# Attention plus experts on one core: another order of TensorE's work inside a unit

## The diff under test

In a step, TensorE runs the first two sets of scores one after the other, then the values pass, the third set, the query projection, transposes 0 and 1, the value projection, the key projection, and transposes 2, 3 and 4. ScalarE's and VectorE's lists are put in an order to match. No operation is added or removed; `inverse` of the third set moves from the next step into its own.

```diff
 # ScalarE
             def step(u, k, scores=True, turns=True, more=True):
                 kp = (k - 1) % ROUND
+                if scores:
+                    for n in range(2):
+                        for h in range(2):
+                            exps(u, k, n, h)
+                    exps(u, k, 2, 0)
                 if more:
                     high_queries_of(u + 1, 1 - k % 2)
                 if scores:
-                    exps(u, k, 0, 0)
-                    exps(u, k, 0, 1)
+                    exps(u, k, 2, 1)
                 if turns:
                     turned(u - 1, kp, 1)
                 if more:
+                    values(u + 1, (k + 1) % ROUND)
                     high_keys(u + 1, 1 - k % 2)
-                if scores:
-                    exps(u, k, 1, 0)
                 if turns:
                     turned(u - 1, kp, 3)
-                if scores:
-                    exps(u, k, 1, 1)
-                if more:
-                    values(u + 1, (k + 1) % ROUND)
-                if scores:
-                    exps(u, k, 2, 0)
-                    exps(u, k, 2, 1)
 # VectorE
                 if scores:
                     minima(u, k, 0)
+                    minima(u, k, 1)
+                    inverse(u, i, 0)
+                if old:
+                    keep(u - 2, 2 * (r if k >= 2 else r - 1) + ko % 2, ko // 2)
+                if scores:
+                    minima(u, k, 2)
+                    inverse(u, i, 1)
+                if turns:
+                    turned(u - 1, kp, 0)
                 if more:
                     low_queries_of(u + 1, 1 - i)
+                if scores:
+                    inverse(u, i, 2)
                 if turns:
-                    inverse(u - 1, 1 - i, 2)
-                if old:
-                    keep(u - 2, 2 * (r if k >= 2 else r - 1) + ko % 2, ko // 2)
-                if turns:
-                    turned(u - 1, kp, 0)
-                if scores:
-                    minima(u, k, 1)
+                    turned(u - 1, kp, 2)
                 if more:
                     low_keys(u + 1, 1 - i)
-                if turns:
-                    turned(u - 1, kp, 2)
-                if scores:
-                    minima(u, k, 2)
-                    inverse(u, i, 0)
-                    inverse(u, i, 1)
                 if turns:
                     turned(u - 1, kp, 4)
 # TensorE
                     scores_of(u, k, 0)
-                if more:
-                    if kn == 0:
-                        pe.wait_ge(d_wqk, 16 * rn)
-                    project_q(kn)
+                    if not isinstance(u, int) or u > 0:
+                        pe.wait_ge(a_e, 6 * u)
+                    scores_of(u, k, 1)
                 if old:
                     pe.wait_ge(a_v, u + 1 if scores else u)
                     pe.wait_ge(v_c, 3 * (u - 1))
                     pe.wait_ge(a_c, 2 * (u - 1))
                     pv(ko)
+                if scores:
+                    pe.wait_ge(a_e, 6 * u + 2)
+                    scores_of(u, k, 2)
+                if more:
+                    if kn == 0:
+                        pe.wait_ge(d_wqk, 16 * rn)
+                    project_q(kn)
                 if turns:
                     pe.wait_ge(g_n, 3 * (u - 1) + 1)
                     turn(u - 1, kp, 0)
                     turn(u - 1, kp, 1)
-                if scores:
-                    if not isinstance(u, int) or u > 0:
-                        pe.wait_ge(a_e, 6 * u)
-                    scores_of(u, k, 1)
                 if more:
+                    if kn == 0:
+                        pe.wait_ge(d_wv, 16 * rn)
+                    if old:
+                        pe.wait_ge(v_n, u - 1)
+                    else:
+                        pe.wait_ge(a_v, u + 1)
+                    project_v(kn)
                     pe.wait_ge(v_q, u + 2)
                     project_k(kn)
                 if turns:
...
                     turn(u - 1, kp, 2)
                     pe.wait_ge(a_c, 2 * (u - 1) + 1)
                     turn(u - 1, kp, 3)
-                if scores:
-                    pe.wait_ge(a_e, 6 * u + 2)
-                    scores_of(u, k, 2)
-                if more:
-                    if kn == 0:
-                        pe.wait_ge(d_wv, 16 * rn)
-                    if old:
-                        pe.wait_ge(v_n, u - 1)
-                    else:
-                        pe.wait_ge(a_v, u + 1)
-                    project_v(kn)
-                if turns:
                     pe.wait_ge(g_n, 3 * (u - 1) + 3)
                     pe.wait_ge(v_c, 3 * (u - 1) + 2)
                     turn(u - 1, kp, 4)
```

## What the kernel has to compute

```python
xn = _layernorm(x)
latent_kv = xn @ w_kv_down
k, v = split(latent_kv @ w_kv_up)          # 16 heads of 64
q = xn @ w_q
att = einsum('bqhd,bkhd->bhqk', q, k) * 64 ** -0.5
att = softmax(where(causal, att, -inf), axis=-1)
y = einsum('bhqk,bkhd->bqhd', att, v)
attn = y.reshape(4, 512, 1024) @ w_out
return x + attn + experts(xn)               # the top-1 expert of each token
```

## Baseline

| what | value |
|---|---|
| time, median of 3 runs | 416.55 us (415.74 to 419.19) |
| the profiled execution's own time | 416.56 us |
| its span | 414.7 us |
| TensorE busy | 387.1 us (93%) |
| VectorE busy | 317.6 us (77%) |
| GpSimd busy | 293.8 us (71%) |
| ScalarE busy | 266.6 us (64%) |
| TensorE busy between 60 and 330 us | 266.20 of 270 us, at the full granted clock |
| chain that ended last, TensorE's share | 65% |

### Its profile

The page is one execution under the profiler, slowest core; times in us unless marked ns, Lnnn a source line. Parts: engine busy times, 40 slices in busy tenths (PEclk is TensorE's granted clock), DMA queues, the critical chain, the costliest instruction groups (busy, mean ns, idle before and its releaser), DMA issues.

```text
span 414.7 us, 8509 instructions
## 1 busy us (share of the span) xinstructions
PE 387.1 (93%) x2572; PEld 261.9 (63%) x2572; DVE 317.6 (77%) x1040; ACT 266.6 (64%) x787; POOL 293.8 (71%) x288
## 2 busy tenths in 40 slices
PE   1896999999999999999999999999999997799996
PEld 0484666666666666666666666666666664545674
DVE  5948888998777777777777777777777777375893
ACT  1717585777666666666666666666666666374882
POOL 2103888788888888888888888888888888821441
PEclk9968999999999999999999999999999999999999
DMA  8100000002000000020000000300000000300011
GB/s 239 48 2 1 0 2 2 0 2 77 2 2 1 2 0 3 2 76 0 1 0 0 1 0 2 126 0 1 0 0 1 0 2 1 104 0 2 0 51 51
DMA packets 11301, 8.31 MB, mean 20 GB/s; under 512 B 1506, under 2 KB 9860, under 8 KB 11268
## 3 DMA queue, kind: packets, MB, share of 16 engines
q1 hardware_dynamic: 11124, 7.88, 6.2%
q10 hardware_dynamic: 144, 0.07, 0.1%
HBM read 4.54 MB, written 1.05 MB: 13 GB/s over the span
## 4 chain that ended last, share of the span: by engine, by line
PE 65%; ACT 16%; issue 7%; DVE 5%; POOL 4%; DMA 2%; SPq 0%; DVEq 0%; ACTq 0%; POOLq 0%
PE by L783 16%; PE s L766 14%; ACT PR L377 11%; PE pt L774 8%; PE bx L739 6%; PE bx L745 6%; POOL PR L296 4%; ACT PT L386 3%; PE pt L903 3%; PE pt L909 2%; PE pt L904 2%; DVE s L569 2%; DMA yT<-in_L_attn_w_kv_up_dram 2%; PE s L877 1%; PE s L726 1%
## 5 line engine op out<-in xcount | busy, mean ns | idle before, releaser
L296 POOL TENSOR_SCALAR PR<-PR,rden 128x512 f32<-128x512 f32 (+3 forms) x256 | 273.7, 1091 | 67.0 <-DVE rden L576 67.0
L569 DVE CUSTOM_DVE_ANT_0 s<-s,pos_qk 128x512 f32<-128x512 f32 (+3 forms) x256 | 119.4, 518 | 32.4 <-PE s L766 27.1
L377 ACT ACTIVATE PR<-s,mn 128x512 f32<-128x512 f32 (+3 forms) x256 | 134.8, 547 | 11.0 <-DVE mn L569 11.0
L774 PE MATMUL pt<-ident,PR 128*128 128x128 f32 x640 | 88.6, 277 | 6.4 <-POOL PR L296 5.9
L774 PEld LDWEIGHTS pt<-ident,PR 128*128 128x128 f32 x640 | 68.8, 141 | 23.5 <-POOL PR L296 14.1
L783 PE MATMUL by<-PT,VS 128*64 128x256 f32 (+3 forms) x512 | 76.0, 439 | 1.2 <-issue 1.2
L582 DVE COPY PT<-pt 128x256 f32<-128x256 f32 (+3 forms) x160 | 69.7, 469 | 5.0 <-PE pt L774 4.8
L386 ACT ACTIVATE PT<-pt 128x512 f32<-128x512 f32 (+2 forms) x96 | 40.5, 464 | 41.5 <-PE pt L774 41.5
L783 PEld LDWEIGHTS by<-PT,VS 128*64 128x64 f32 x512 | 34.1, 136 | 47.2 <-issue 42.5
L377 ACT ACTIVATION_READ_ACCUMULATOR PR<-s,mn 128x1 f32 x256 | 58.0, 227 | 0.0
L766 PE MATMUL s<-KH,QH 64*128 64x512 f32 (+3 forms) x256 | 50.2, 388 | 5.7 <-ACT PR L377 2.6
(11 more groups left out here) (180 smaller groups left out, 486.9 us busy)
## 6 DMA issues: line engine op xcount, KB each, us to landing
w_qk<-w_later SPq DMA_DIRECT2D x3, 512.0 KB, 3.1
yT<-in_L_attn_x_dram SPq DMA_DIRECT2D x4, 256.0 KB, 3.9
yT<-in_L_attn_w_kv_up_dram SPq DMA_DIRECT2D x4, 256.0 KB, 7.1
PR<-in_L_attn_x_dram SPq DMA_DIRECT2D x4, 256.0 KB, 4.1
w_v<-w_later SPq DMA_DIRECT2D x3, 256.0 KB, 2.5
out_dram<-VS SPq DMA_DIRECT2D x3, 256.0 KB, 2.3
yT<-in_L_attn_w_q_dram SPq DMA_DIRECT2D x1, 512.0 KB, 7.4
w_later<-in_L_attn_w_out_dram SPq DMA_DIRECT2D x1, 512.0 KB
```

Of the source, the lines that this page charges most:

```text
L296: last = nc.gpsimd.tensor_scalar(rows, rows, rden[i][:, col:col + 1], None, ALU.mult)
L377: last = nc.scalar.activation(PR[i][h][:, ROWS[j]:ROWS[j] + w], src[:, c0:c0 + w], ACT.Exp, scale=-1.0, bias=mn[i][:, col:col + 1], accum_ ...
L569: last = nc.vector.tensor_tensor_reduce(out=src[:, c0:c0 + w], in0=src[:, c0:c0 + w], in1=pos_qk[:, 512 - w:512], scale=1.0, scalar=3.0e38 ...
L774: last = nc.tensor.transpose(dst[:, c0 + t * P:c0 + (t + 1) * P], PR[i][h][:, ROWS[j] + t * P:ROWS[j] + (t + 1) * P], ident[:])
```

## Measured

The kernel now needs 4.0% more time.

| | before | after |
|---|---|---|
| time, median of 4 runs each | 417.65 us | 433.46 us (433.01 to 435.01) |
| ratio to before, 95% interval | 1 | 1.0402 (1.0351 to 1.0454) |
| span of the profiled execution | 414.7 us | 431.3 us |

The kernel is slower by 4.0%; the two medians alone would give 3.8%, which lies inside the interval. At a mean granted clock of 0.979, the runs of the kernel before spanned 416.1 to 417.9 us; a run of the changed kernel at 0.980 spanned 432.0 us, so the clock accounts for little of the loss.

A forecast was written before the change was run, and what follows sets the result against it. TensorE was taken to set the pace in the 30 overlapping units; stalls of 0.5 + 0.1 less 0.2 us gave 0.4 us a unit, over about 28 units some 11 us: 427 us, range 419 to 434.

The forecast's parts named there:

- two short handoffs: VectorE to TensorE, each unit: key projection waits for QL, about 0.1 us; next unit's scores wait for KL, about 0.5 us.
- a closed gap: TensorE's unit end, where the third set's four transposes stretch over 0.72 us: a gapless order wins some 0.2 us a unit.

## Afterwards

### Why the prediction was right in direction and short in size

The direction was right: slower by over 1% had a chance of 0.80. The size was not: 10.5 us were forecast and 15.8 us measured, at the very top of the range of 419 to 434 us (433.46 us; the ratio 1.0402 times the 417.65 us of before would be 434.4).

The main cause of the loss: with the new order TensorE stops each time VectorE is held up. With the once-only work moved to where VectorE waits anyway and VectorE's loop written out, in the new order of work, the kernel took 425.23 us instead of 433.46, which is 8.2 of the 15.8 us; the ratio to the kernel before fell from 1.040 to 1.020. In the trace the six units behind such a hold-up took 11.66 to 12.40 us instead of 10.14 to 10.33, 10.6 us of a span that grew by 16.6 us. With both hold-ups gone, the trace has 5.3 us left over the kernel before in the first two units and 4.0 us in the 29 units after them.

The step that failed was to multiply: two short handoffs were to cost 0.6 us and a closed gap to win 0.2 us, and the prediction made of this "0.4 us a unit, over about 28 units some 11 us". It took one ordinary unit as a model for all, and put VectorE's hold-ups (loop turns, once-only work) and the first units at nothing. That 11 us came as near to the outcome as they did is luck: the ordinary unit lost a third of what was forecast, and a cost that the sum did not have made up for it.

- The ordinary unit lost 0.13 us and not 0.4. The stalls were sized nearly right: 0.23 us for QL, the low part of the queries that VectorE makes (forecast 0.1), and 0.50 us ahead of the unit's last transposes (forecast 0.5, put down to VectorE's copy of the transposes before them and KL, the low part of the keys, together; the trace shows the copy alone). The gain was sized too low: closing the gap at the unit's end was to bring 0.2 us, but the new unit's 10.28 us less its 0.73 us of waits leave 9.55 us where the old unit took 10.15, a gain of 0.6. Scores of the first two sets, for example, take 1.71 us in one piece and took 0.89 and 1.01 us apart.
- The long units were not foreseen. Before, the hold-ups were already there (VectorE stood still for 2.48 us at a loop turn) and cost nothing, since 10.15 us was the unit's length with them and without them. The new order puts the minima of two sets, the copy of the values pass, the minima of the third set and the copy of transposes 0 ahead of QL on VectorE, and TensorE waits for QL even in an ordinary unit; and the third set of scores now asks for the first set's exponentials right after the values pass. Of VectorE's idle time 1.43 us come only after all that, and are no help; in the old order all of it, 2.14 us, lay where a hold-up could use it up. A hold-up of 2.6 us therefore made a unit about 2 us longer.
- It isn't one wait that does it. With the third set alone put back, the kernel took 424.58 us and TensorE no longer waited for that set, but the loop-turn units still took 12.2 and 12.3 us, through QL and the copy of the values pass. With the query projection put back as well they took 11.9 and 12.1 us (426.44 us in all), and with the value projection moved behind transposes 3 too, 11.3 us each (423.54 us).
- The first two units were not counted. They took 22.88 us instead of 18.74. TensorE's idle time in them grew from 3.78 to 5.72 us (in unit 0 of after 1.35 us for the exponentials and 1.41 us for KL), and its busy time from 14.96 to 17.16 us, at a lower granted clock (1.00 stands for 2.4 GHz; the other level is 1.2 GHz). The windows show it, first before (units 0 and 1), then after: the stretch, its length, the busy time of TensorE's matmuls and weight loads, VectorE, ScalarE and GpSimd, the granted clock, the DMA share and GB/s.

```profile
29.13:37.48 8.35, 7.19 (x37) 4.94 (x37) 7.26 (x30) 4.51 (x15) 0.10 (x1) 0.73 0.01 2
37.48:47.87 10.39, 7.77 (x58) 5.73 (x58) 8.32 (x30) 7.20 (x23) 9.22 (x8) 1.00 0.00 1
```

```profile
29.78:41.23 11.45, 8.55 (x36) 6.64 (x36) 7.43 (x31) 6.04 (x19) 6.07 (x5) 0.57 0.01 1
41.23:52.66 11.43, 8.61 (x56) 7.35 (x56) 8.31 (x29) 7.20 (x22) 9.54 (x10) 0.85 0.00 1
```

Whether the new order brought the lower clock about stays open; no run separated the two.

### What to carry to other kernels

Before reordering a pipelined loop, list for each handoff how long the consumer would have gone on without it, and set beside that the worst hold-up of the producer, not its ordinary pace: loop turns, once-only work, the first rounds. An engine with a fifth of its time free can still stop another if its free time lies behind the handoffs that matter. And read the length of every unit, not only that of one: here the 23 units without a hold-up told 2.65 us of a loss of 16.6.

### What the runs showed of the hardware

A turn of VectorE's loop costs it 2.43 to 2.60 us in which it waits for nothing that the profile shows, in the kernel before as in the changed one; with the loop written out the 2.60 us became 0.36. In the run with the once-only work moved, a second such pause of 0.68 us followed a few instructions later at unit 14 (0.72 us at unit 22), and the unit took 12.82 us instead of 12.40. The Trainium skill, "Runtime: NRT & Kernel Launch", section "Instruction fetch mechanics", says that a taken branch to code outside what is already fetched has to wait for that code to be loaded. The trace agrees with a pause at the branch; it doesn't show the loading itself.

TensorE's same matmuls of 29 units, about 2,090 records, were busy for 13.4 us less, by their modelled ends, in the new order, in which the first two sets of scores stand together. From the first start to the next operation's start, these two sets took 1.71 us together and 0.89 and 1.01 us apart; transposes 0 and 1 took 0.79 us ahead of the value projection, and 1.02 us ahead of scores. What makes them shorter was not tried apart.
